# Two attentions with their batch loops written out, and a reordered first expert, on one Trainium2 core

### What is the reference?

```python
x = x + softmax_attention(layernorm(x), ctx)          # 16 heads of 16, 512 x 512 scores each
x = x + ffn_of_the_chosen_expert(layernorm(x))        # one of 8 experts per batch
x = x + sigmoid_attention(layernorm(x), ctx)          # 16 heads of 16, q and k normalised per head
# the last layer, on h = layernorm(x), 4096 rows:
logits = h @ Wr + br
top_vals, top_idx = top_k(logits, 2)
w = softmax(top_vals)
# each of 8 experts takes its best cap = 640 rows
xe = h[tok]                                           # 8 x 640 rows, gathered
y = gelu(xe @ W1 + b1) @ W2 + b2
out = zeros_like(h).at[tok].add(y * gate)
x = x + layernorm(out + h)
```

### What was edited?

All engines but SyncE call `batch` eight times instead of running a loop, in both attentions. In `route` the slot number is split into row and lane by an integer shift and a mask. In `experts` expert 0's lane compare is cut into four pieces and comes behind the row compare; TensorE sums the three parts of the place in one bank as the pieces come and the gate's parts in another bank after them; the place is read ahead of the gate, in fewer steps; and VectorE waits for expert 0's gathers before it begins the compares of experts 1 and 2.

```diff
# softmax attention: act, pool, dve, pe; sigmoid attention: act, pool, dve, pe
-            batches(pe, batch)
+            for b in range(B):
+                batch(b, b % 2, b == 0, b == B - 1)
...
# route
-            step_of(V.tensor_scalar(slot_row[:], slot[:], float(P), None, ALU.is_ge))
-            for k in range(2, CT):
-                step_of(V.scalar_tensor_tensor(slot_row[:].rearrange(flat), slot[:].rearrange(flat), float(k * P),
-                                               slot_row[:].rearrange(flat), ALU.is_ge, ALU.add))
+            step_of.beside(V.tensor_scalar(slot_row[:], slot[:], SLOT_BITS, None, ALU.logical_shift_right))
+            step_of(V.tensor_scalar(slot_lane[:], slot[:], P - 1, None, ALU.bitwise_and))
             step_of.beside(V.tensor_copy(row[:], slot_row[:]))
-            step_of.beside(V.scalar_tensor_tensor(lane[:].rearrange(flat), slot_row[:].rearrange(flat), -float(P),
-                                                  slot[:].rearrange(flat), ALU.mult, ALU.add))
+            step_of.beside(V.tensor_copy(lane[:], slot_lane[:]))
...
# experts, VectorE: one_hot
-                V.tensor_tensor(lane_hot[e % 2][:], repeated(lanes[:], (0, T), (1, P)), repeated(lane_e, (1, T), (0, P)),
-                                ALU.is_equal).then_inc(lane_ready, 1)
...
+                for j in range(1, PLACES):
+                    load(j)
+                for i in range(PIECES):
+                    some = slice(TP * i, TP * (i + 1))
+                    V.tensor_tensor(lane_hot[e % 2][:, some, :], repeated(lanes[:], (0, TP), (1, P)),
+                                    repeated(lane_e[:, some], (1, TP), (0, P)), ALU.is_equal).then_inc(lane_ready, 1)
+                for j in range(PLACES, PAYLOADS):
+                    load(j)
...
# experts, VectorE: read_slots
-                dve.wait_ge(slots_ready, e + 1)
-                step(V.tensor_copy(filled[:], ps_slots[:, 0:PAYLOADS * CT].rearrange("p (j c) -> p j c", j=PAYLOADS)))
+                dve.wait_ge(slots_ready, 1 if e == 0 else slots_done(e))
+                found = ps_slots[:, 0:PAYLOADS * CT].rearrange("p (j c) -> p j c", j=PAYLOADS)
+                if e > 0:
+                    step(V.tensor_copy(filled[:], found))
+                    found = filled
+                step(V.scalar_tensor_tensor(index[:, 0, :], found[:, 0, :], 0.0, spare[:], ALU.is_equal, ALU.mult))
+                step(V.scalar_tensor_tensor(index[:, 1, :], found[:, 1, :], float(P), index[:, 0, :], ALU.mult, ALU.add))
+                V.tensor_tensor(place[:, e, :], found[:, 2, :], index[:, 1, :], ALU.add).then_inc(place_ready, 1)
+                if e == 0:
+                    dve.wait_ge(slots_ready, slots_done(e))
+                    step(V.tensor_copy(filled[:, PLACES:, :], ps_first_gates[:, PLACES * CT:PAYLOADS * CT].rearrange(
+                        "p (j c) -> p j c", j=PAYLOADS - PLACES)))
                 step(V.tensor_tensor(index[:, 2, :], filled[:, 3, :], filled[:, 4, :], ALU.add))
                 step(V.tensor_tensor(gate[:, e, :], index[:, 2, :], filled[:, 5, :], ALU.add))
-                step(V.scalar_tensor_tensor(index[:, 0, :], filled[:, 1, :], float(P), filled[:, 2, :], ALU.mult, ALU.add))
-                step(V.tensor_tensor(index[:, 1, :], filled[:, 0, :], spare[:], ALU.mult))
-                step(V.tensor_tensor(index[:, 1, :], spare[:], index[:, 1, :], ALU.subtract))
-                V.tensor_tensor(place[:, e, :], index[:, 0, :], index[:, 1, :], ALU.add).then_inc(place_ready, 1)

             one_hot(0)
             read_slots(0)
+            dve.wait_ge(gathered[0], 16 * CT)
             one_hot(1)
             one_hot(2)
             read_slots(1)
...
# experts, TensorE, in place of slots(0)
+            def first_slots():
+
+                pe.wait_ge(row_ready, PLACES)
+                for bank, js in ((ps_slots, slice(0, PLACES)), (ps_first_gates, slice(PLACES, PAYLOADS))):
+                    if js.start > 0:
+                        pe.wait_ge(row_ready, PAYLOADS)
+                    for t in range(T):
+                        if js.start == 0 and t % TP == 0:
+                            pe.wait_ge(lane_ready, t // TP + 1)
+                        mm = nc.tensor.matmul(bank[:, js.start * CT:js.stop * CT], lane_hot[0][:, t, :],
+                                              row_hot[0][:, t, js].rearrange("p j c -> p (j c)"), start=(t == 0), stop=(t == T - 1))
+                    mm.then_inc(slots_ready, 1)
```

More of the change, by code:

```diff
@@ L379, in batch @@
                             ffn.transposed(act, 0)
-            batches(act, batch)
+            for b in range(B):
+                batch(b, b % 2, b == 0, b == B - 1)
             sums_of(B - 1, 3)
@@ L472, in batch @@
                 add_output_bias(b, first)
-            batches(pool, batch)
+            for b in range(B):
+                batch(b, b % 2, b == 0, b == B - 1)
             ffn.invert_deviation(pool, 0)
@@ L648, in batch @@
                             ffn.centre(dve, 0)
-            batches(dve, batch)
+            for b in range(B):
+                batch(b, b % 2, b == 0, b == B - 1)
             ffn.scale_bias(dve)
@@ L2194, in route @@
     assert E * TH == P
+    SLOT_BITS = 7
     ctx = ExitStack()
@@ L2222, in route @@
         same, earlier = sb("same", [P, P], BF16), sb("earlier", [P, P], BF16)
-        slot, slot_row = sb("slot", [P, E, T]), sb("slot_row", [P, E, T])
+        slot, slot_row, slot_lane = (sb(n, [P, E, T], I32) for n in ("slot", "slot_row", "slot_lane"))
+        assert P == 128 and SLOT_BITS == 7
         ps_key = [ps(f"key{h}", [P, S]) for h in range(HALVES)]
@@ L2429, in experts, with steps_until, slots_read, slots_done @@
     HALF = CAP // 2
-    PAYLOADS = 6
+    PAYLOADS, PLACES = 6, 3
+    PIECES = 4
+    TP = T // PIECES
+    FIRST_STEPS, STEPS = 5, 5
+    def steps_until(e):
+        return 0 if e == 0 else FIRST_STEPS + STEPS * (e - 1)
+    def slots_read(e):
+        return FIRST_STEPS if e == 0 else steps_until(e) + 1
+    def slots_done(e):
+        return e + 2
     LATE = 2
@@ L2468, in experts @@
         ps_y = [ps(f"y{i}", [P, S]) for i in range(2)]
-        ps_slots = ps_t[1]
+        ps_slots, ps_first_gates = ps_t[1], ps_y[0]
         added, total_in, stored = sem("added"), [sem(f"total_in{i}") for i in range(B)], sem("stored")
@@ L2666, in one_hot @@
                 if e >= 2:
-                    dve.wait_ge(slots_ready, e - 1)
+                    dve.wait_ge(slots_ready, slots_done(e - 2))
                 lane_e, row_e = lane[:, e, :], row[:, e, :]
-                V.tensor_tensor(lane_hot[e % 2][:], repeated(lanes[:], (0, T), (1, P)), repeated(lane_e, (1, T), (0, P)),
-                                ALU.is_equal).then_inc(lane_ready, 1)
                 hot = row_hot[e % 2]
@@ L2674, in one_hot, with load @@
                 dve.wait_ge(row_ready, PAYLOADS * e + 1)
-                for j in range(1, PAYLOADS):
-                    load = numbers[:, j - 1, :] if j < 3 else gate_parts[:, j - 3, e, :]
-                    V.tensor_tensor(hot[:, :, j, :], hot[:, :, 0, :], repeated(load, (1, T), (0, CT)), ALU.mult
+                def load(j):
+                    number = numbers[:, j - 1, :] if j < PLACES else gate_parts[:, j - PLACES, e, :]
+                    V.tensor_tensor(hot[:, :, j, :], hot[:, :, 0, :], repeated(number, (1, T), (0, CT)), ALU.mult
                                     ).then_inc(row_ready, 1)
+                for j in range(1, PLACES):
[6 more added lines that the diff above has]
+                    load(j)
             def read_slots(e):
-                done = [6 * e]
+                done = [steps_until(e)]
                 def step(ins):
@@ L2811, in transposes @@
                     if i == 1:
-                        pe.wait_ge(fill, 6 * (min(e + 1, E - 1) if e > 0 else 0) + 1)
+                        pe.wait_ge(fill, slots_read(min(e + 1, E - 1) if e > 0 else 0))
                     elif i == 2 or e > 0:
@@ L2821, in transposes @@
                     mm.then_inc(turned, 1)
+            def first_slots():
[9 more added lines that the diff above has]
+                    mm.then_inc(slots_ready, 1)
             def slots(e):
-                pe.wait_ge(lane_ready, e + 1)
+                pe.wait_ge(lane_ready, PIECES * (e + 1))
                 pe.wait_ge(row_ready, PAYLOADS * (e + 1))
-                if e >= 1:
-                    pe.wait_ge(fill, 6 * (e - 1) + 1)
-                    pe.wait_ge(xT_ready, 3 * max(e - 2, 0) + 2)
+                pe.wait_ge(fill, slots_read(e - 1))
+                pe.wait_ge(xT_ready, 3 * max(e - 2, 0) + 2)
                 for t in range(T):
@@ L2832, in slots @@
                 mm.then_inc(slots_ready, 1)
-            slots(0)
+            first_slots()
             transposes(0)
```

### What did one profiled run look like?

One profiled execution on the slowest core, in us unless ns is written; L12 is line 12 of the kernel. 1 busy time (PEld: TensorE's weight loads), 2 busy tenths in 40 slices (PEclk: granted clock), 3 DMA queues, 4 the chain that ended last, 5 costly groups with the idle time before them and its releaser, 6 DMA issues. The chain is left out here.

```text
span 1680.1 us, 23204 instructions
## 1 busy us (share of the span) xinstructions
PE 1455.7 (87%) x6906; PEld 688.0 (41%) x6906; DVE 910.5 (54%) x2115; ACT 802.0 (48%) x1458; POOL 484.6 (29%) x464
## 2 busy tenths in 40 slices
PE   3999998999899989999899989989982079999994
PEld 1232433323232324554333433333331058877773
DVE  2878777686777764545144434434536812233194
ACT  1366555464554563332587768767860021122260
POOL 3213122120303003334132123113301125556565
PEclk8799999898998999999999999999995579999997
DMA  8636153452517122115175367446615004445552
GB/s 139 135 64 85 39 72 61 53 73 43 75 31 83 24 58 75 51 51 96 31 88 77 72 78 100 75 76 75 89 37 179 13 26 113 116 117 157 136 184 81
DMA packets 130830, 135.52 MB, mean 81 GB/s; under 512 B 20574, under 2 KB 118246, under 8 KB 130726
## 3 DMA queue, kind: packets, MB, share of 16 engines
q1 hardware_dynamic: 121798, 120.33, 39.4%
q0 software_dynamic: 7920, 13.12, 3.7%
q10 hardware_dynamic: 1008, 0.92, 0.2%
HBM read 54.61 MB, written 24.64 MB: 47 GB/s over the span
## 5 line engine op out<-in xcount | busy, mean ns | idle before, releaser
L541 DVE TENSOR_REDUCE a_neg_max<-a_max 128x1 f32<-128x512 f32 x512 | 325.5, 682 | 101.8 <-PE a_max L741 93.7
L354 ACT ACTIVATE arena<-a_score 128x512 f32<-128x512 f32 x512 | 280.9, 597 | 206.5 <-PE a_score L762 200.0
L1770 ACT ACTIVATE c_probs<-c_score 128x512 f32<-128x512 f32 x512 | 268.1, 619 | 62.0 <-PE c_score L2054 46.5
L741 PE MATMUL a_max<-k_stack,q_stack 97*128 97x512 bf16 x512 | 208.7, 410 | 33.1 <-DVE a_neg_max L541 17.5
L762 PE MATMUL a_score<-q_stack,k_stack 100*128 100x512 bf16 x512 | 203.3, 401 | 19.4 <-DMA q_stack<-a_neg_rows 11.8
L2054 PE MATMUL c_score<-q_stack,k_stack 96*128 96x512 bf16 x512 | 156.8, 390 | 17.9 <-ACT c_probs L1770 8.1
L2860 PE MATMUL e_ps_y<-d_w,e_hT 128*128 128x256 f32 x640 | 141.5, 383 | 4.0 <-DVE e_y L2751 3.1
L776 PE MATMUL a_pv<-arena,a_v_ones 128*32 128x512 f32 x1024 | 144.4, 638 | 0.2 <-ACT a_sums L335 0.2
L2638 ACT ACTIVATE e_hT<-e_ps_h,d_b 128x640 f32<-128x640 f32 x64 | 50.8, 794 | 192.8 <-PE e_ps_h L2845 192.8
L2845 PE MATMUL e_ps_h<-e_xT,d_w 128*128 128x320 f32 x512 | 141.9, 438 | 0.5 <-ACT e_xT L2631 0.5
L2068 PE MATMUL c_pv<-c_probs,arena 128*32 128x512 f32 x1024 | 140.3, 620 | 0.0
(11 more groups left out here) (413 smaller groups left out, 1995.6 us busy)
## 6 DMA issues: line engine op xcount, KB each, us to landing
d_w<-mw SPq DMA_DIRECT2D x16, 1024.0 KB, 7.4
k_stack<-a_parts SPq DMA_DIRECT2D x96, 128.0 KB, 4.4
q_stack<-a_parts SPq DMA_DIRECT2D x96, 128.0 KB, 6.2
k_stack<-c_parts SPq DMA_DIRECT2D x84, 128.0 KB, 6.4
q_stack<-c_parts SPq DMA_DIRECT2D x84, 128.0 KB, 7.7
q_stack<-fw SPq DMA_DIRECT2D x16, 512.0 KB, 4.0
a_ctxT<-ctxT SPq DMA_DIRECT2D x8, 512.0 KB, 3.7
a_values<-a_sums SPq DMA_DIRECT2D x128, 32.0 KB, 2.0
```

Source lines behind the costliest of these rows:

```text
L354: nc.scalar.activation(probs[:, kc, hh, :], ps_score[hh % 2][:], ACT.Exp, scale=SCALE).then_inc(probs_ready, 1)
L541: nc.vector.tensor_reduce(neg_max[:, (v // HG) % 2, s, v % HG:v % HG + 1], ps_max[(4 * v + s) % MX_RING][:], AX.X, ALU.max, negate=True).t ...
L741: nc.tensor.matmul(ps_max[(4 * v + s) % MX_RING][:], q_stack[par][0:K_MAX, v, s * P:(s + 1) * P], k_stack[par][0:K_MAX, v, :], start=True, ...
L1770: nc.scalar.activation(probs[:, kc, hh, :], ps_score[hh][:], ACT.Sigmoid, scale=SCALE).then_inc(probs_ready, 1)
```

### What were the times without the change?

| what | us |
|---|---|
| median of 3 runs (lowest, highest) | 1683.13 (1681.25, 1689.78) |
| the profiled execution's own time | 1681.85 |
| its span in the profile | 1680.1 |
| TensorE matmul busy | 1455.7 (87%) |
| VectorE busy | 910.5 (54%) |
| ScalarE busy | 802.0 (48%) |
| GpSimd busy | 484.6 (29%) |
| first lane compare of expert 0 (VectorE, start 1327.03) | 4.42 |
| `place` of expert 0 written (VectorE, start 1335.43) | 0.17 |
| five gathers of expert 0 (GpSimd, from 1335.90) | 5.11, 0.99, 4.02, 1.01, 0.95 |
| three chained compares of `slot_row` in `route` | 1.34 |

### Did it help?

Change in run time: -2.5%.

| what | before, us | after, us |
|---|---|---|
| median of 4 runs (lowest, highest) | 1683.43 (1681.25, 1689.78) | 1643.76 (1637.29, 1644.84) |
| the profiled execution's own time | 1681.85 | 1637.29 |

The ratio is 0.975, with a 95% interval of 0.9714 to 0.9787: faster by 39.7 us of the medians. From here on "page" is the page of one profiled execution. These are lines of the page of the changed kernel: the span, the busy time of each engine, and the granted TensorE clock in 40 slices (tenths of full speed).

The account below looks back on a forecast made before the run. The prediction took TensorE to set the pace in both changed places, attentions and experts. Gains of 11.5 + 6 + 10 = 27.5 us were to bring 1683 us to about 1656 us, range 1644 to 1671.

Parts of the forecast that it names:

- the softmax attention's 6 us: Softmax attention: TensorE's waits for VectorE of 2.99 and 3.05 us behind the two jumps go, about 6 us.
- the base that it started from: Whole kernel: the time before the change, 1683 us, from which the summed gain of 27.5 us was taken.
- The sigmoid attention's 11.5 us: Sigmoid attention: a jump back costs about 5.8 us, and removing the two jumps of three passes saves 11.5 us.
- on all four engines: Sigmoid attention: writing the batches out takes the jumps away on all four engines, 11.5 us for two jumps.
- The first expert's 10 us: Slot numbers and first expert: 7.1 us from gathers, about 1.8 us from earlier counting, about 1 us from shift and mask.
- 2.8 forecast: Ahead of the places: earlier counting and place read save about 1.8 us, shift and mask about 1 us.
- 7.1 forecast: First expert: keeping VectorE's lane compares away from two slow gathers saves 4.1 + 3.0 = 7.1 us.
- a stall at each of the seven written-out seams: Both attentions: code stalls at written-out seams cost 44 us against 10 gained, about 1717 us; chance of slower 0.04.

### Why was the prediction right in kind and too small?

The prediction was 1656 us by a sum of 27.5 us: 11.5 for the sigmoid attention's two jumps, 6 for the softmax attention's, 10 for the slot numbers and the first expert. The main cause of the measured gain is what it named, the loops' jumps and the first expert's late gathers: the softmax attention's loops alone were worth 9.4 us and all the rest alone 19.6 us. Measured were 1643.76 us, below the forecast range of 1644 to 1671.

**The step that failed is the softmax attention's 6 us, and with it TensorE's granted clock, for which the sum held nothing, neither in this term nor in the base that it started from.** The 6 us was read from two pauses of TensorE behind the jumps, 2.99 and 3.05 us. In the two profiles the stage became 20.5 us shorter; with this attention alone written out the kernel gained 9.4 us (3.7 to 15.1, so that run alone does not rule the 6 us out), and with loops of one pass, which never jump back, 10.7 us. Two things were missed. First, a jump leaves more than one pause: ScalarE and VectorE both come back late. Timeline of all engines, kernel before, first jump:

```profile
265.81 2.16 ACT L354 ACTIVATE arena<-a_score 128x512 f32<-128x512 f32 x4 [2.51 <-PE a_pv L776]
266.12 0.69 DVE L541 TENSOR_REDUCE a_neg_max<-a_max 128x1 f32<-128x512 f32 x1 [2.39 <-issue]
266.47 0.39 PE L762 MATMUL a_score<-q_stack,k_stack 100*128 100x512 bf16 x1 [1.51 <-ACT arena L354]
```

TensorE lost 1.51 us here, 8 us ahead of the 2.99 us that the prediction counted. Of those 2.99 us about 1 us stays with this attention written out:

```profile
273.09 0.39 PE L744 MATMUL a_max<-k_stack,q_stack 97*128 97x512 bf16 x1 [0.98 <-DVE a_neg_max L543]
```

So this jump cost 1.51 + 2.99 - 0.98 = 3.5 us.

Second, TensorE's granted clock. In the traces shown, a pause of TensorE that ends when the rows of the maxima land is followed by a stretch at half the clock (1.2 in place of 2.4 GHz), sometimes short, sometimes long. Stretches of 5 us of the kernel before; the columns are time, busy time (instructions) of TensorE, its weight loads, VectorE, ScalarE and GpSimd, granted clock, DMA share and GB/s:

```profile
300.00:305.00 5.00, 2.87 (x12) 0.86 (x9) 3.89 (x6) 1.08 (x2) 3.83 (x5) 0.91 1.15 123
305.00:310.00 5.00, 5.00 (x16) 0.87 (x14) 2.07 (x3) 2.08 (x4) 0.00 (x0) 0.50 0.77 86
310.00:315.00 5.00, 5.00 (x15) 1.13 (x14) 3.86 (x9) 1.50 (x3) 0.00 (x0) 0.50 0.00 0
315.00:320.00 5.00, 5.00 (x25) 1.28 (x22) 2.92 (x5) 2.75 (x5) 0.00 (x0) 0.72 0.00 0
```

The same stretches with the softmax attention alone written out:

```profile
300.00:305.00 5.00, 3.41 (x13) 0.92 (x15) 4.03 (x7) 2.22 (x4) 3.03 (x5) 0.86 1.17 131
305.00:310.00 5.00, 5.00 (x22) 1.15 (x18) 2.92 (x8) 1.89 (x4) 0.00 (x0) 0.80 0.39 52
310.00:315.00 5.00, 5.00 (x33) 1.58 (x26) 4.85 (x10) 3.40 (x8) 0.00 (x0) 1.00 0.01 1
```

The pauses ahead were 2.13 and 1.59 us. What each is worth can be read from the steps between the batches; the mark is GpSimd's `a_rstd`, made once for each batch. Kernel before:

```profile
199.22 1.01 POOL L420 TENSOR_TENSOR a_rstd<-a_var_eps,a_minus_half 128x4 f32<-128x4 f32 x1 [38.84 <-DVE a_var_eps L501]
274.29 1.01 POOL L420 TENSOR_TENSOR a_rstd<-a_var_eps,a_minus_half 128x4 f32<-128x4 f32 x1 [44.82 <-DVE a_var_eps L501]
350.84 1.01 POOL L420 TENSOR_TENSOR a_rstd<-a_var_eps,a_minus_half 128x4 f32<-128x4 f32 x1 [47.02 <-DVE a_var_eps L501]
```

With the softmax attention alone written out:

```profile
272.51 1.01 POOL L421 TENSOR_TENSOR a_rstd<-a_var_eps,a_minus_half 128x4 f32<-128x4 f32 x1 [41.50 <-DVE a_var_eps L503]
344.75 1.01 POOL L421 TENSOR_TENSOR a_rstd<-a_var_eps,a_minus_half 128x4 f32<-128x4 f32 x1 [41.72 <-DVE a_var_eps L503]
416.04 1.01 POOL L421 TENSOR_TENSOR a_rstd<-a_var_eps,a_minus_half 128x4 f32<-128x4 f32 x1 [40.96 <-DVE a_var_eps L503]
```

Written out, the steps are 72.2 and 71.3 us. In the loop the step with a jump and only a short stretch is 75.1 us (274.29 - 199.22), about 3.5 us more, as by the pauses; the step without a jump but with a long stretch is 76.6 us (350.84 - 274.29), 5 us more. The changed kernel's profile has one step of 76.7 us as well, where its own long stretch lies (about 443 to 455 us). Of the eight profiles taken, three keep this loop. In 65 to 565 us, stretches in which some 5 us are wholly at half the clock number 3, 2 and 3 in these and 1, 0, 0, 0 and 3 in the other five. So part of the 20.5 us is clock that falls differently from run to run.

How much can be estimated. The clock was at half for 75.5 us of the softmax stage in the profile of before and for 47.8 us in that of the changed kernel. Among the five profiles without this loop, 27.1 us more at half the clock (41.6 and 68.7) went with 13.4 us more of stage (547.3 and 560.7), so about half of such time is lost. By this, an estimate, about 14 of the 20.5 us are clock. With half of that time taken off, the stage is 531.5 to 535.1 us in the three profiles with the loop and 523.8 to 526.5 us in the five without: about 8 us for both jumps, where 6 were forecast.

The clock's part is not all chance. The mean granted clock was 0.933 over the 31 runs of the kernel before and 0.937 over the 20 runs with only this attention's jumps gone (written out, or in loops of one pass); by these means about 225 and 210 us of a run were at half the clock. Why fewer are is not shown.

**The base.** The 1656 us also stood on the first three runs of the kernel before, median 1683.13 us. Later its median was 1676.29 us in 31 runs and 1673.98 us in 11, while the changed kernel stayed at 1644.0. Measured again beside those 11 runs the whole change gained 31.8 us (24.4 to 39.2, which takes in the sum's 27.5 us), and its two parts timed apart 9.4 and 19.6 us. The 39.7 us are therefore about 30 us of change and some 7 to 9 us of where the first runs of before fell. These 7 to 9 us are also the larger part of the 12 us by which the forecast missed; the softmax attention's term, 9.4 us measured alone for 6, is some 3 us of it.

**The sigmoid attention's 11.5 us** held: the stage went from 460.5 to 449.1 us, 11.4 us. The reason is narrower than "on all four engines": with ScalarE's stream alone written out the kernel gained 11.6 us (4.9 to 18.4), because ScalarE stood idle for 7.6 and 7.1 us at the jumps and TensorE waited for it. That the sum came out within 0.1 us is luck in part: of the 11.4 us, 9.0 lie in the six steps from batch to batch that hold both jumps (344.1 to 335.1 us), and 2.4 us outside of them.

**The first expert's 10 us** held as a sum: 77.7 to 67.9 us from the last router matmul to the first turned rows. Of it 2.9 us lie ahead of the places (2.8 forecast) and 7.0 us between the places and the first transpose (7.1 forecast). The reason given for the 7 us, keeping the compares away from the gathers, fits the kernel before. These are the compares of experts 1 and 2 there:

```profile
1335.52 4.42 DVE L2669 TENSOR_TENSOR e_lane_hot<-d_lanes,d_lane 128x4096 bf16<-128x4096 bf16 x1
...
1341.39 4.42 DVE L2669 TENSOR_TENSOR e_lane_hot<-d_lanes,d_lane 128x4096 bf16<-128x4096 bf16 x1
```

The two slow gathers ended at 1341.01 and 1346.63 us, about 1 us after these compares had. But the wait that was to keep them away was only a small part of it: with VectorE's wait taken out again the stretch from the places to the first transpose grew from 8.5 to 9.8 us, not back to 15.5. The rest came with two other parts of the change, which no run takes apart. Expert 1's compare begins later, 2.3 us after the places (1308.13 to 1310.43 us without the wait) in place of 0.1 us, so that the first gather runs ahead of it; and it is cut from one of 4.42 us into four of about 1.2 us. The Trainium skill, "SBUF — State Buffer", section "SBUF: two separate sides", says that a VectorE operation with two inputs in SBUF and a GpSimd operation that reads SBUF take turns on a shared port for whole instructions. The trace agrees: a gather, which reads its places from SBUF, was held for up to 4 us beside a 4.42 us compare, and for 1 us beside pieces of 1.2 us.

The side on which the time might have come out longer, a stall at each of the seven written-out seams, did not show: the later steps of written-out batches are 68 to 72 us where no long half-clock stretch lies.

### What carries over to other kernels?

A loop's jump costs what the engine that sets the pace, here TensorE, has to wait through, so look for idle time without a releaser on the engines that it waits for; writing out one of their streams alone may be enough. Where GpSimd's indirect gathers run beside long VectorE operations on two SBUF inputs, begin those later or cut them into pieces before adding a wait; here both together left 1.3 us for the wait. And price the granted clock of the profile that a forecast starts from: a forecast in absolute time needs more than three runs of the kernel before, when its runs spread by 1.5%.

### What did the runs show of the hardware that was not expected?

- ScalarE's two jumps back in the sigmoid attention left 7.6 and 7.1 us of idle time that nothing releases. At the first jump of the softmax attention VectorE stood idle for 2.39 us that nothing releases, and ScalarE for 2.51 us that the profile puts down to a TensorE matmul.
- Behind pauses of TensorE of nearly the same length the granted clock fell to half for times that differ: a 1.81 us pause was followed by over 10 us at half the clock (without the gather wait, at 375 us), and a 1.83 us pause by one 5 us stretch with a mean of 0.66 (the changed kernel, at 370 us).
- Runs of one kernel scatter with this clock: the 31 runs of the kernel before went from 1668.15 us at a mean granted clock of 0.941 to 1692.59 us at 0.920.
